# Own order of stages for each engine, first taps off VectorE, and the rows of unkept tokens made in the expert phase

## What was changed

Each engine gets an order of its own, ORDER, in place of the one list. For the gates the weights are loaded and the tokens stream; a second small product adds the high and low parts and turns the result. The count of routed tokens is added up by TensorE from a tile `seen` that GpSimd keeps. Every unit has its own `pre` tile that keeps its halo; the first tap is made by ScalarE and added by GpSimd, and VectorE makes two taps. The rows of unkept tokens, and the loads and stores for them, leave the first phase; the expert phase loads x, s and xs for 512 tokens in each pass, makes these rows on ScalarE and VectorE, and scatters those that are not kept. SiLU in the expert phase is made from Tanh and one more product.

```diff
+ORDER = {
+    "PE": [
+        ("kT", 0), ("z", 0), ("z", 1), ("xT", 0), ("sc", 0), ("vT", 0), ("gates", 0), ("unit", 0), ("logits", 0), ("out", "prev"), ("route", 0),
+        ("unit", 1), ("kT", 1), ("U", 0), ("unit", 2), ("PV", 0), ("vT", 1), ("inter", 0), ("unit", 3), ("decays", 0), ("sc", 1), ("unit", 4),
+        ("U", 1), ("unit", 5), ("PV", 1), ("out", 0), ("inter", 1),
+    ],
+    "ACT": [
+        ("kT", 0), ("rms", "prev"), ("stats", 0), ("xn", 0), ("norms", 0), ("xT", 0), ("silu_z", 0), ("gates", 0), ("silu_z", 1), ("oHi", "prev"),
+        ("pre", 0), ("tap", 0), ("logits", 0), ("pre", 1), ("kT", 1), ("softplus", 0), ("U", 0), ("out", "prev"), ("norms", 1), ("tap", 1),
+        ("osq", 0), ("pre", 2), ("tap", 2), ("rms", 0), ("silu", 0), ("pre", 3), ("silu", 1), ("tap", 3), ("decays", 0), ("oHi", 0), ("U", 1),
+        ("pre", 4), ("squares", 0), ("silu", 2), ("tap", 4), ("silu", 3), ("pre", 5), ("tap", 5), ("out", 0), ("osq", 1), ("silu", 4), ("silu", 5),
+    ],
+    "DVE": [
+        ("rms", "prev"), ("stats", 0), ("xn", 0), ("k_sum", 0), ("og", "prev"), ("xT", 0), ("vscale", 0), ("D", 0), ("vp", 0), ("oLo", "prev"),
+        ("kw", 0), ("P", 0), ("logits", 0), ("D", 1), ("softplus", 0), ("route", 0), ("k_sum", 1), ("Sscan", 0), ("kw", 1), ("vscale", 1),
+        ("e_split", 0), ("conv", 0), ("factor", 0), ("vp", 1), ("rms", 0), ("conv", 1), ("og", 0), ("conv", 2), ("cumT", 0), ("P", 1), ("oLo", 0),
+        ("conv", 3), ("Sscan", 1), ("squares", 0), ("conv", 4), ("conv", 5),
+    ],
+    "POOL": [
+        ("halo", 0), ("halo", 1), ("halo", 2), ("qd", 0), ("og", "prev"), ("halo", 3), ("rms", "prev"), ("tap", 0), ("cd", 0), ("cd", 1),
+        ("halo", 4), ("tap", 1), ("slots", 0), ("tap", 2), ("route", 0), ("og", 0), ("tap", 3), ("factor", 0), ("halo", 5), ("tap", 4), ("tap", 5),
+    ],
+    "SP": [
+        ("eb", 1), ("xn", 0), ("qdbd", 0), ("qbd", 1), ("vbd", 0), ("drop_out", 0), ("vbd", 1), ("s_out", "prev"), ("qdbd", 1), ("cum_out", 0),
+        ("e_out", 0), ("qbd", "next"), ("cum_in", 0), ("spread", 0), ("s_out", 0), ("xs_out", 0),
+    ],
+}
+NEXT = {"stats", "xn", "xT", "gates", "logits", "route", "factor", "softplus", "e_split", "decays", "cumT", "e_out", "spread", "xs_out", "unit", "pre", "conv", "silu",
+        "squares", "tap", "halo", "slots", "drop_out", "cum_out", "cum_in"}
+FRONT, FIRST, WHOLE, LAST, TAIL = "front", "first", "whole", "last", "tail"
+
+
+def part_of(order, part):
+
+    return [s for s in order if {
+        FRONT: s[0] in NEXT or s[1] == "next",
+        FIRST: s[1] != "prev",
+        WHOLE: True,
+        LAST: s[0] not in NEXT and s[1] != "next",
+        TAIL: s[1] == "prev",
+    }[part]]
+
...
-        "gates": [("m0", "g")],
+        "gates": [("m0", "gw")],
+        "logits": [("m0", "g")],
...
-    xs = [sb(f"xs{i}", [P, 2, D]) for i in range(2)]
+    xs = sb("xs", [P, 2, D])
+    staged = [xs, xn]
...
+    tap0 = sb("tap0", [P, 2, GT])
+    wg = tap0[:, 0, 0:KC * NG].rearrange("p (k c) -> p k c", k=KC)
+    pre = [sb(f"pre{i}", [P, 2, GT + 3]) for i in range(NU)]
...
+                elif kind == "drop_out":
+                    sp.wait_ge(drop_step, 2 * (g.n + 2))
+                    sp.sem_inc(sp_held, 1)
+                    sp.dma_start(row(drop_tab, g.n + 1), drop[nxt][:, :]).then_inc(drop_stored, 16)
...
-                elif kind == "xr":
-                    q = g.chunk(c)
-                    after(sp, ob_ready, q)
-                    sp.sem_inc(sp_held, 1)
-                    sp.dma_start(xr[:, :], row(x_q, q)).then_inc(xr_loaded, 16)
...
-                elif kind == "ob_out":
-                    q = g.chunk(c)
-                    sp.wait_ge(ob_ready, q + 1)
-                    sp.sem_inc(sp_held, 1)
-                    sp.dma_start(row(out_q, q), ob[:, :]).then_inc(ob_stored, 16)
...
                 elif kind == "gates":
+                    open_bank(g, "m0", "gw")
+                    pe.wait_ge(emptied["kv"], g.fill("kv", "x1"))
+                    for k in range(KC):
+                        for j, a in enumerate((xT_hi, xT_lo)):
+                            mm = pe.matmul(bank["m0"][0:2 * NG, 0:GT], wg_hl[:, k, :, :].rearrange("p a c -> p (a c)"), a[:, k, :],
+                                           start=(k == 0 and j == 0), stop=(k == KC - 1 and j == 1))
+                    mm.then_inc(filled["m0"], 1)
+                elif kind == "logits":
+
                     open_bank(g, "m0", "g")
-                    pe.wait_ge(emptied["kv"], g.fill("kv", "x1"))
                     for t in range(2):
-                        dst = bank["m0"][:, 2 * t * NG:2 * (t + 1) * NG]
-                        tk = slice(t * P, (t + 1) * P)
-                        for k in range(KC):
-                            for j, a in enumerate((xT_hi, xT_lo)):
-                                mm = pe.matmul(dst, a[:, k, tk], wg_hl[:, k, :, :].rearrange("p a c -> p (a c)"),
-                                               start=(k == 0 and j == 0), stop=(k == KC - 1 and j == 1))
+                        mm = pe.matmul(bank["m0"][:, t * NG:(t + 1) * NG], gw[:, t * P:(t + 1) * P], stack[:, :], start=True, stop=True)
                     mm.then_inc(filled["m0"], 1)
                 elif kind == "route":
 
                     open_bank(g, "m0", "r")
                     pe.wait_ge(route_step, ROUTE * (g.n + 1) + 6)
                     flat = oh[:, :, :].rearrange("p t e -> p (t e)")
-                    pe.matmul(bank["m0"][:, 0:2 * E], tri[:, :], flat, start=True, stop=True)
-                    pe.matmul(bank["m0"][:, 2 * E:4 * E], ones[:, :], flat, start=True, stop=True).then_inc(filled["m0"], 1)
+                    pe.matmul(bank["m0"][:, 0:2 * E], tri[:, :], flat, start=True, stop=False, skip_group_check=True)
+                    pe.matmul(bank["m0"][:, E:2 * E], ones[:, :], oh[:, 0, :], start=False, stop=False, skip_group_check=True)
+                    after(pe, seen_step, 2 * (g.n + 1))
+                    pe.matmul(bank["m0"][:, 0:2 * E].rearrange("p (t e) -> p t e", t=2), ones[:, :], seen[:, :].unsqueeze(1).to_broadcast([P, 2, E]),
+                              start=False, stop=True, skip_group_check=True).then_inc(filled["m0"], 1)
...
                 elif kind == "gates":
+                    act.wait_ge(filled["m0"], g.fill("m0", "gw"))
+                    act.copy(gw[:, :], bank["m0"][0:2 * NG, 0:GT]).then_inc(emptied["m0"], 1)
+                elif kind == "logits":
...
-                    after(act, conv_step, 6 * (U - 1))
-                    after(act, halo_saved, U - 1)
-                    act.copy(pre[c % 2][:, :, 3:3 + GT], bank[b][:, :].rearrange("p (j t) -> p j t", j=2)).then_inc(pre_ready, 1)
+                    act.wait_ge(halo_in, U + 1)
+                    act.copy(pre[c][:, :, 3:3 + GT], bank[b][:, :].rearrange("p (j t) -> p j t", j=2)).then_inc(pre_ready, 1)
                     if 2 * c < QT:
                         after(act, qbd_loaded, 128 * (g.n + 1))
                         after(act, qd_ready, g.n + 1)
                     y = unit_channels(nxt, c)
                     act.activation(y[:, 0, :], bank[b][:, 0:GT], ACT.Copy, scale=cw[:, 2 * c, 3:4])
                     act.activation(y[:, 1, :], bank[b][:, GT:2 * GT], ACT.Copy, scale=cw[:, 2 * c + 1, 3:4]).then_inc(emptied[b], 1)
+                elif kind == "tap":
+                    U = NU * (g.n + 1) + c
+                    act.wait_ge(pre_ready, U + 1)
+                    after(act, first_tap_ready, U)
+                    for j in range(2):
+                        op = act.activation(tap0[:, j, :], pre[c][:, j, 0:GT], ACT.Copy, scale=cw[:, 2 * c + j, 0:1])
+                    op.then_inc(tap_ready, 1)
...
-                elif kind == "fd":
-                    q = g.chunk(c)
-                    mine = nxt if c == "prev" else g.parity
-                    after(act, ob_stored, 16 * q)
-                    act.wait_ge(xs_ready, 2 * (g.n + (c != "prev")))
-                    act.activation(fd[:, :], xs[mine][:, 1 if c == "prev" else c, :], ACT.Silu).then_inc(fd_ready, 1)
...
-                    part = bank["m0"][:, 0:4 * NG].rearrange("p (t a c) -> p t a c", t=2, a=2)
-                    dve.tensor_tensor(gl[:, :, :], part[:, :, 0, :], bias_row[:, :].unsqueeze(1).to_broadcast([P, 2, NG]), ALU.add).then_inc(gl_ready, 1)
-                    dve.wait_ge(gl_ready, g.n + 2)
-                    dve.tensor_tensor(gl[:, :, :], gl[:, :, :], part[:, :, 1, :], ALU.add).then_inc(emptied["m0"], 1)
+                    dve.tensor_tensor(gl[:, :, :], bank["m0"][:, 0:2 * NG].rearrange("p (t c) -> p t c", t=2),
+                                      bias_row[:, :].unsqueeze(1).to_broadcast([P, 2, NG]), ALU.add).then_inc(emptied["m0"], 1)
...
-                    m0 = bank["m0"]
                     dve.wait_ge(filled["m0"], g.fill("m0", "r"))
-                    dve.tensor_tensor(rank[:, :, :], m0[:, 0:2 * E].rearrange("p (t e) -> p t e", t=2),
```

(183 more changed lines are left out.)

90 lines of the change are left out of this document (42 added, 48 removed).

## The computation

```python
xn = _layernorm(x)
# s: the recurrence
mixed = silu(causal_conv4(xn @ W_qkv.T))        # 1536 channels, 4 taps each
q, k, v = split(mixed); z = xn @ W_z.T
beta = sigmoid(xn @ W_b.T)
g = -exp(A_log) * softplus(xn @ W_a.T + dt_bias)
S = S * exp(g) + outer(l2norm(k), v * beta)     # for each token and head
o = (l2norm(q) * HD ** -0.5) @ S
s = (o * rsqrt(mean(o * o) + 1e-6) * silu(z)) @ W_out.T
# the experts
probs = softmax(xn @ W_sw + b_sw); routes = argmax(probs)
xs = xn * (pmax / stop_gradient(pmax))
keep = position_within(routes) < 1024
f = where(keep, gelu(xs @ W1[e] + b1[e]) @ W2[e] + b2[e], xs)
out = x + s * silu(f)
```

## Baseline

| | |
|---|---|
| time, median of 3 runs | 3317.39 us |
| the profiled execution, its time | 3321.89 us |
| its span | 3319.8 us |
| TensorE matmul busy | 3024.4 us, 91% |
| VectorE busy | 2195.3 us, 66% |
| ScalarE busy | 1879.1 us, 57% |
| GpSimd busy | 1155.3 us, 35% |
| mean granted TensorE clock | 0.956 |

### One profiled run, no edit

One profiled execution on the slowest core, in us unless ns is written; L12 is line 12 of the kernel. 1 busy time (PEld: TensorE's weight loads), 2 busy tenths in 40 slices (PEclk: granted clock), 3 DMA queues, 4 the chain that ended last, 5 costly groups with the idle time before them and its releaser, 6 DMA issues. The chain is left out here.

```text
span 3319.8 us, 80346 instructions
## 1 busy us (share of the span) xinstructions
PE 3024.4 (91%) x29205; PEld 2609.2 (79%) x29205; DVE 2195.3 (66%) x4658; ACT 1879.1 (57%) x3160; POOL 1155.3 (35%) x1370
## 2 busy tenths in 40 slices
PE   6989898989899888988896799999999999999997
PEld 5878787878788788878785688888788887878886
DVE  5888888888898889888885344444444444444444
ACT  4656656666665666666664355555455555555553
POOL 2343434343443434343434232232233333322232
PEclk9989999999999999999997899999999999999999
DMA  2333324332324242323333422141412122221311
GB/s 86 99 103 94 114 82 110 86 114 82 114 82 120 81 118 82 113 86 110 90 99 94 146 80 89 39 152 44 149 33 96 47 98 67 92 82 40 133 45 48
DMA packets 233307, 302.09 MB, mean 91 GB/s; under 512 B 43641, under 2 KB 126201, under 8 KB 232945
## 3 DMA queue, kind: packets, MB, share of 16 engines
q1 hardware_dynamic: 210416, 243.63, 24.0%
q0 software_dynamic: 22528, 53.31, 5.0%
HBM read 192.11 MB, written 68.22 MB: 78 GB/s over the span
## 5 line engine op out<-in xcount | busy, mean ns | idle before, releaser
L464 PE MATMUL bank_pj<-xT_hi,wT_hi 128*128 128x256 f32 x2048 | 638.7, 312 | 82.3 <-issue 40.7
L1329 DVE TENSOR_TENSOR hid_lo<-hid,hid_hi 128x512 fp32r<-128x512 f32 x256 | 202.8, 792 | 624.5 <-ACT hid_hi L1289 624.5
L465 PE MATMUL bank_pj<-xT_lo,wT_hi 128*128 128x256 f32 x2048 | 609.0, 297 | 0.0
L466 PE MATMUL bank_pj<-xT_hi,wT_lo 128*128 128x256 f32 x2048 | 608.2, 297 | 0.0
L464 PEld LDWEIGHTS bank_pj<-xT_hi,wT_hi 128*128 128x128 f32 x2048 | 421.1, 206 | 124.5 <-issue 77.9
L465 PEld LDWEIGHTS bank_pj<-xT_lo,wT_hi 128*128 128x128 f32 x2048 | 422.6, 206 | 0.7
L466 PEld LDWEIGHTS bank_pj<-xT_hi,wT_lo 128*128 128x128 f32 x2048 | 420.5, 205 | 0.0
L903 DVE SCALAR_TENSOR_TENSOR kv<-pre,cw,kv 128x256 f32<-128x256 f32 x768 | 355.9, 511 | 9.2
L1154 POOL TENSOR_TENSOR s_rows<-s_rows,y 128x512 f32<-128x512 f32 x60 | 77.7, 1295 | 782.6 <-ACT y L1274 781.2
L1324 DVE TENSOR_TENSOR w_lo<-w_raw,w_hi 128x512 fp32r<-128x512 f32 x256 | 214.7, 839 | 137.2 <-ACT w_hi L1269 137.2
L1033 POOL COPY halo<-pre 128x6 f32<-128x6 f32 x192 | 74.8, 390 | 590.0 <-ACT pre L664 577.8
(11 more groups left out here) (239 smaller groups left out, 7977.7 us busy)
## 6 DMA issues: line engine op xcount, KB each, us to landing
w_raw<-in_W SPq DMA_DIRECT2D x64, 1024.0 KB, 8.0
xg<-in_x SPq DMA_DIRECT2D x32, 512.0 KB, 4.5
qbd<-qc SPq DMA_DIRECT2D x256, 64.0 KB
EB<-e_tab SPq DMA_DIRECT2D x256, 64.0 KB, 2.2
cumbc<-cum_tab SPq DMA_DIRECT2D x128, 128.0 KB, 2.8
xs_tab<-xs SPq DMA_DIRECT2D x32, 512.0 KB, 3.4
vbd<-v_tm SPq DMA_DIRECT2D x256, 64.0 KB, 2.0
qdbd<-cumbc SPq DMA_DIRECT2D x256, 64.0 KB, 2.1
```

The source lines that it names most:

```text
L464: pe.matmul(dst, ah, bh, start=i == 0, stop=False)
L465: pe.matmul(dst, ah, bl, start=False, stop=False)
L466: mm = pe.matmul(dst, al, bh, start=False, stop=i == len(pairs) - 1)
L1329: dve.tensor_tensor(hid_lo[f % 2][:, :], hid[f % 2][:, :], hid_hi[f % 2][:, :].bitcast(F32), ALU.subtract).then_inc(hid_lo_ready, 1)
```

## Timing with the edit

Faster: a run takes 0.56% less time than it did.

The changed kernel takes 3299.46 us (median of 5 runs, 3296.4 to 3306.97), against 3319.42 us before (5 runs, 3314.16 to 3326.2): a ratio of 0.9944, 95% interval 0.9925 to 0.9963. It is faster by 0.6%, where 3.7% was forecast, and it lies above the forecast range.

The account below looks back on a forecast made before the run. First phase bound by TensorE and VectorE waiting for each other, expert phase by TensorE: 3317 - 110 (waits) - 20 (clock) + 10 (expert phase), about 3195 us, range 3100 to 3290 us.

Parts of the forecast that it names:

- 20 us of clock: First phase: a steadier TensorE gives back some granted clock, 0.94 there against 1.00 in the expert phase, say 20 us.
- 10 us lost in the expert phase: Expert phase: late loads of the first rows and a longer last drain add 10 us.
- Which limit holds: First phase: TensorE and VectorE, neither full, wait for each other in turn; expert phase: TensorE 99% busy, VectorE 47%.
- A third of the taps off VectorE: First phase: 107 us for k and v, half as much again for q, some 160 of VectorE's 1338 us.
- GpSimd stays far from full: First phase: GpSimd gains six additions of about 1.3 us per group, loses some products, and keeps ample room.
- Two thirds of three waits gone: First phase, TensorE: decay tile (72 us), z banks (37), issue gap (41) shrink 100 of 150 us; some 110 over 32 groups.
- VectorE's added operations: Expert phase: about 16 of 0.8 us, 13 us in a pass of 86; VectorE ends near 62%, mostly hidden.
- The way to a slower kernel: Chain ScalarE-GpSimd-VectorE-ScalarE costs TensorE 3 us more per group, expert steps await loads: some 130 us, 3430 us; slower 0.09.

## Review

### Why the prediction was right in direction and wrong in size

The prediction was 3195 us: 110 us of TensorE's waits and 20 us of clock won in the first phase, 10 us lost in the expert phase. The profiled executions say 65 us won and 40 us lost. The main cause of the small outcome is that two parts of the change took back what the rest gave, in about equal shares. GpSimd's additions of the first tap block VectorE: with the addition replaced by writes of the same length the kernel took 3243.6 us, 56 less than the changed kernel's 3299.5. And VectorE's product of the Tanh stands one step too late in the expert phase: with it one step earlier the kernel took 3232.2 us, 67 less. The two were not run together, and the differences carry some 5 us between two chips.

- **Which limit holds: right.** The prediction took the first phase as TensorE and VectorE waiting for each other, and the expert phase as TensorE's. One group takes 52.9 us instead of 54.7 (from the starts of its routing products in the trace). Over 1500 us of the first phase TensorE's wait for the decay tile fell from 67 to 10 us, and that for the z banks from 36 us to almost none.
- **A third of the taps off VectorE, 160 us: the step that failed in the first phase.** The prediction priced the taps that stay at the 0.51 us that they took while GpSimd was often idle. With GpSimd adding tiles beside them they take 0.65 us, and the small operation that finishes the variance 1.17 us, not 0.18. VectorE's busy time went from 46.6 us in a group to 45.5, some 36 us over 32 groups. With the first taps put back on VectorE the kernel took 3327.5 us, so the whole move is worth 28 us; 39 of the first phase's 65 us come from the rest of the change. The prediction saw that GpSimd stays far from full and counted its work as free; the question was which VectorE instructions it runs beside. The Trainium skill, "SBUF — State Buffer", section "Who interferes with whom", says that a VectorE instruction with two SBUF inputs contends with a GpSimd instruction that reads SBUF, not with one that only writes it, and that the port pair they share is an exclusive lock. The traces agree: all 71 taps that started during an addition took 1.37 to 1.54 us and ended 0.28 or 0.29 us after it, and all 104 that started during a write took 0.47 to 0.49 us.
- **Two thirds of three waits gone, 110 us in all: the term of the sum that failed; it came to some 11 us.** Two of them nearly vanished, but the third, a gap in which the trace shows no wait, gave no reason to shrink with VectorE's load: such gaps grew from 41 us to 81 (65 before the first transposes of k in a loop pass, 16 in the small products before them), and a new wait of 44 us for the normed tokens came. TensorE's idle time between 200 and 1700 us went from 163 to 160 us; in a group that is 5.7 us after 6.1. The block is about half of what was missed. With the addition replaced by writes VectorE is busy for 41.6 us in a group, 5.0 less than before the change, which is the 160 us over 32 groups that were counted on; TensorE's idle time is then 4.3 us, some 58 us won of the 110. The rest stood in the gaps without a wait (64 us between 200 and 1700 us in that run) and the wait for the normed tokens (29 us); why these came was not tried.
- **The 20 us of clock: right in kind, and too small for the first phase.** TensorE's busy time in a group fell from 48.7 to 47.2 us. The products of the projections start 0.12 us apart at the higher clock (2.4 GHz) and 0.21 at the lower (1.2 GHz); before the change 84% of them came at the shorter distance, after it 92%. With the stretches at the lower clock counted at half their length, the busy time is 45.5 us before and 45.3 after. So some 1.3 of the 1.5 us are clock, an estimate of 40 us over 32 groups: the larger part of what the first phase won. In the expert phase the clock fell from 1.00 to 0.98, behind the new waits.
- **10 us lost in the expert phase: the wrong term.** The prediction counted VectorE's added operations by their length, and these do hide: without the rows of unkept tokens the kernel took 3308.8 us, no less. What it left out is the place of the four products of the Tanh. The kernel before stored the last row 29.5 us into a pass, and the gathered tokens landed just in time; with the products one step later it is 34.8 us, and TensorE waits up to 5.5 us in a pass, 46 us in 13 passes. It left out a gain too: with the product in time the phase takes 1454 us where it took 1481. Tanh in place of SiLU ends two table loads of 1.28 us in each pass on ScalarE; TensorE's wait of 0.9 us that followed some 4 us behind them in each pass, 12.8 us in all, is gone, and so are three gaps without a wait, 7.1 us. What the table loads alone cost was not tried.
- **The way to a slower kernel: half there.** It named the chain of a unit through ScalarE and GpSimd, and late loads of the added rows. The loss came from the blocked taps instead, and from the late product. Its own sum does not come out either: 130 us more than 3317 is 3447, not 3430.

### What to carry to other kernels

Before work is moved to an idle GpSimd, list what VectorE runs in that stretch: here the taps, which read two operands from SBUF, paid for GpSimd operations that read SBUF beside them with 129 us, the 0.65 us of a tap in place of 0.48 on 768 taps, against the 184 us that were to be won. And where an in-order queue stores one batch before it fetches the next, look for the slack at the far end (here 0.1 to 6 us) before a step is put in front of the store.

### What the hardware showed that was not expected

A short operation can lose several times its length by the block. The one that finishes the variance has 16 columns and took 0.18 us; after the change it takes 1.17 us on average, which is 57 us from 200 to 1700 us. In one group it ran from 821.87 to 823.95 us, beside a GpSimd product that ran from 821.50 to 823.93. The steps of VectorE's polynomial, as short, met no GpSimd operation in either order and took 0.19 us before and after.

TensorE stops around the end of its loop, which takes two groups, with no wait that the trace shows:

```profile
867.85 1.82 PE L560 MATMUL bank_o<-S,qdbd 128*32 128x32 f32 x105
871.56 0.56 PE L560 MATMUL bank_o<-S,qdbd 128*32 128x32 f32 x23 [1.88 <-issue]
875.61 0.68 PE L515 MATMUL bank_kt<-ident,kv 128*128 128x128 f32 x2 [3.50 <-issue]
```

It stands still for 5.4 us, in the middle of 128 small products and again before the first instruction of the next loop pass. The trace's DMA records show instruction loads of 16 KB at 869.1 and 872.8 us; for which engine, they don't say. The Trainium skill, "Runtime: NRT & Kernel Launch", section "Instruction fetch mechanics", says that a taken branch outside the loaded window makes the engine wait for a load of instructions. The second gap agrees with that in its place and in a load inside it; the first lies in straight code, which that sentence does not cover. That the new order, which puts the small products last in the loop, made these gaps grow from 41 to 81 us was not tried.
